# Two mixtures of experts: routing in two batches, and coefficient rows spread over the partitions through DRAM

## The chip, the cores and the metric

One NeuronCore of one Trainium2 chip runs the whole program. The metric is the device time of one execution in microseconds (us). A profiled execution also gives the start and length of every instruction on TensorE (PE; its weight loads are PEld), VectorE (DVE), ScalarE (ACT), GpSimd (POOL) and the DMA queue of SyncE (SP).

## What is computed

The input is `x`, 8 sequences of 256 tokens with 128 features. Four parts follow each other; each one adds to `x` the gated output of a block that reads a modulated layer norm of `x`: four Mamba-2 layers, a first mixture of experts, an attention of 16 heads, a second mixture. The change touches the two mixtures alone:

```python
h = _layernorm(x, axis=-1) * (1 + cb) + sb
x = x + gb * _L0_ffn_ref(h, ...)
...
# first mixture: E, K, F_EXP, F_SHARED = 16, 2, 64, 128
shared_out = jax.nn.silu(x @ shared_gate_w) * (x @ shared_up_w) @ shared_down_w
router_probs = jax.nn.softmax(x_flat @ router_w, axis=-1)
topk_probs, topk_idx = jax.lax.top_k(router_probs, K)
coeff = jnp.einsum('tk,tke->te', topk_probs, jax.nn.one_hot(topk_idx, E, dtype=x.dtype))
def expert_step(acc, ws):
    g, u, d, c = ws
    inter = jax.nn.silu(x_flat @ g) * (x_flat @ u)
    return (acc + inter @ d * c[:, None], None)
routed, _ = jax.lax.scan(expert_step, jnp.zeros((T, h), dtype=x.dtype), (gate_w, up_w, down_w, coeff.T))
return routed.reshape(b, s, h) + shared_out
# second mixture: the same with 16 experts of width 32, two shared ones of width 64,
# and the two weights divided by their sum + 1e-9
```

## The kernel before

`program` runs four stages one after the other, each in a block of its own with the engines meeting between two blocks: `mamba`, `mixture` for the first mixture (with `pr`, the beginning of the attention's projections), `attention`, `mixture` for the second, and then `store`, which writes all of `x_tok` (1 MB) to the output in one DMA.

The 2048 tokens are 16 chunks of 128 and 4 units of 512. `x_tok` holds them with the tokens on the partitions; `hT` holds the modulated norm turned, with the features on the partitions. All experts are computed for all tokens. Experts are packed into groups that fill 128 partitions: two of width 64 in the first mixture (R = 8 routed groups and one shared, G = 9), four of width 32 in the second (R = 4, G = 5). PSUM has eight banks of 128x512 floats.

The opening of `mixture` works on all 16 chunks. POOL first clears `cop` (L1436) and takes the reciprocal roots (L1439). VectorE aggregates the statistics (L1544) and writes the norm `xn` of all chunks (L1553). TensorE turns four units into four banks (L1468), ACT shifts and scales them into `hT` (L1516), and TensorE makes the logits of all 16 chunks (L1474). It then runs the gate and up products of two groups ahead (L1449) and waits. VectorE does the routing: it copies the logits (L1560), takes the largest eight (L1562), finds their places (L1568), makes one-hot rows (L1572), the weights from ACT's exponentials (L1520, L1575 to L1582), and the coefficients `oh[0]` (L1584, L1585). `split3` (L1379) cuts each into three bf16 parts, TensorE turns these (L1482), and VectorE copies them to `coT` (L1591).

Then come the steps, one for each unit and group. `gate_up` makes two 128x512 products (L1449). `coefficients` spreads the group's coefficients over the 128 partitions by a matmul with the 0/1 matrix `mo.sel` into one of two banks (L1454); the shared group has none. ACT takes the silu (L1527). VectorE's `mix` multiplies it with the up product (L1602) and by the coefficients from PSUM (L1606). `down` (L1461) accumulates into the unit's one bank, and `add` (L1614, L1620) multiplies by the gate and adds to `x_tok`, before attention also with statistics (L1623). TensorE's order in a step is

```python
coefficients(u, g); down(u, g - 1); gate_up(u, g + 1)
```

so gate and up run one group ahead and `it` has three buffers. The first three units are a hardware loop (`Fori`), the last is written out. VectorE adds a unit after the mix of the next unit's first group. In the last unit of the first mixture the attention's first projections are put between the steps: TensorE at g = 2 to 7, ACT at 3 to 8, VectorE at 0, and POOL (L1689 to L1738), which clears and lays out the attention's tensors right after the reciprocal roots. SP does nothing in a mixture but set counters.

## Time and profile before

| | before |
|---|---|
| median of 3 runs | 914.87 us (913.73 to 918.04) |
| the profiled execution's own time | 913.15 us |
| its span | 911.4 us |
| TensorE busy | 730.4 us (80%) |
| VectorE busy | 640.7 us (70%) |
| ScalarE busy | 472.0 us (52%) |
| GpSimd busy | 285.2 us (31%) |
| DMA | 11.63 MB, mean 13 GB/s |

Times of instructions count from the start of the span. The first mixture lies between 487 and 636 us, the second between 819 and 906. "Granted clock" (PEclk) is the mean share of TensorE's full 2.4 GHz that it was given in a stretch: 0.50 is 1.2 GHz. An fp32 matmul is recorded as two instructions, so one gate or up product is "x2". Rows marked `issue` name no releaser. In a timeline, instructions of one kind that follow each other closely are merged into one row with their count.

### The profile page before, as it was taken

What the parts mean: (1) busy time and instruction counts of PE and PEld (TensorE: products, weight loads), DVE (VectorE), ACT (ScalarE), POOL (GpSimd) and SP (SyncE); (2) the same over time, 40 slices, a digit from 0 to 9 for tenths busy, and PEclk for the clock granted to TensorE, in tenths of its full rate; (3) what the DMA queues carried; (4) which work ended last, traced back from release to release, by engine and by line L of the source; (5) the groups of instructions that cost most, each with busy time, mean ns of one, the idle gap of its engine ahead of it and who ended that gap; (6) DMA issues with size and microseconds to landing.
All of it is one profiled execution on the core that took longest, in us unless ns stands there. A gap on an engine that the chain in (4) does not pass through costs nothing. (4 is left out here: it accounts for less than half of the span.)

```text
span 911.4 us, 15772 instructions
## 1 busy us (share of the span) xinstructions
PE 730.4 (80%) x5395; PEld 464.7 (51%) x5453; DVE 640.7 (70%) x1504; ACT 472.0 (52%) x927; POOL 285.2 (31%) x281
## 2 busy tenths in 40 slices
PE   4278788888898888888762699998889898877896
PEld 4145455555555555555551465555445555545554
DVE  2766998999999999989867545554466666635554
ACT  2258778878777777777611112222255565543121
POOL 2518674444444554555326000022403030001000
PEclk9989999999999999999865699999599999996898
DMA  5301200000110000000000000000000000000001
GB/s 144 126 2 26 47 13 11 5 2 2 17 29 8 3 2 2 2 3 2 1 1 1 0 1 0 0 1 0 1 2 1 2 1 2 1 1 0 1 0 46
DMA packets 24835, 11.63 MB, mean 13 GB/s; under 512 B 15245, under 2 KB 22954, under 8 KB 24762
## 3 DMA queue, kind: packets, MB, share of 16 engines
q1 hardware_dynamic: 22250, 9.90, 3.9%
q10 hardware_dynamic: 2512, 0.79, 0.4%
q8 instruction: 41, 0.67, 0.3%
q14 instruction: 32, 0.26, 0.1%
HBM read 7.15 MB, written 1.05 MB: 9 GB/s over the span
## 5 line engine op out<-in xcount | busy, mean ns | idle before, releaser
L595 PE MATMUL bank<-hnT,wi_all 128*128 128x512 f32 x192 | 109.6, 683 | 19.0 <-DVE cv L1163 7.6
L2041 DVE TENSOR_REDUCE mx<-bank 128x2 f32<-128x512 f32 x128 | 83.8, 687 | 57.7 <-PE bank L1901 57.7
L1163 DVE SCALAR_TENSOR_TENSOR cv<-bank,par,cv 128x510 f32<-128x510 f32 x144 | 107.2, 745 | 23.6 <-ACT cv L894 20.2
L1193 DVE SCALAR_TENSOR_TENSOR eb<-eb,Gs 128x512 f32<-128x512 f32 x128 | 117.5, 931 | 2.9 <-DVE ms L1224 0.7
L1527 ACT ACTIVATE f_sg<-bank 128x512 f32<-128x512 f32 x56 | 33.4, 598 | 127.1 <-PE bank L1449 127.0
L1994 ACT ACTIVATE Pt<-bank 128x512 f32<-128x512 f32 x128 | 69.5, 595 | 52.7 <-PE bank L1915 52.6
L1901 PE MATMUL bank<-km,q 32*128 32x256 f32 x512 | 78.2, 422 | 21.0 <-ACT Pt L1994 13.9
L1602 DVE TENSOR_TENSOR f_it<-f_sg,bank 128x512 f32<-128x512 f32 x56 | 38.5, 687 | 72.1 <-PE bank L1449 57.5
L979 ACT ACTIVATE eb<-bank 128x512 f32<-128x512 f32 x128 | 72.7, 596 | 17.3 <-PE bank L733 17.1
L1915 PE MATMUL bank<-qm,km 32*128 32x256 f32 x512 | 74.0, 405 | 0.9 <-ACT Pt L1994 0.9
L1901 PEld LDWEIGHTS bank<-km,q 32*128 32x128 f32 x512 | 49.6, 196 | 47.9 <-issue 41.0
L1461 PEld LDWEIGHTS bank<-moe_down,f_it 128*128 128x128 f32 x448 | 59.0, 196 | 29.2 <-issue 17.6
L733 PE MATMUL bank<-eb,dtx 128*32 128x128 f32 x1024 | 49.3, 291 | 23.3 <-DVE eb L1193 20.6
L1461 PE MATMUL bank<-moe_down,f_it 128*128 128x128 f32 x448 | 62.0, 283 | 5.8 <-DVEq L1608 4.7
L1449 PE MATMUL bank<-f_hT,moe_gate 128*128 (+1 forms) x112 | 61.4, 631 | 0.0
L1449 PE MATMUL bank<-f_hT,moe_up 128*128 (+1 forms) x112 | 59.0, 609 | 0.0
L595 PEld LDWEIGHTS bank<-hnT,wi_all 128*128 128x128 f32 x192 | 34.1, 204 | 47.3 <-issue 16.6
L894 ACT ACTIVATE cv<-bank,par 128x512 f32<-128x512 f32 x64 | 50.3, 786 | 12.3 <-PE bank L595 12.2
L453 POOL TENSOR_TENSOR cv<-cv,prod 128x510 f32<-128x510 f32 (+2 forms) x48 | 54.9, 1145 | 3.7 <-ACT cv L894 1.2
L478 POOL TENSOR_TENSOR rs<-ms,mhalf 128x4 f32<-128x4 f32 x16 | 16.3, 1022 | 118.3 <-DVE ms L1224 118.3
L733 PEld LDWEIGHTS bank<-eb,dtx 128*32 128x32 f32 x1024 | 23.0, 111 | 55.8 <-DVE eb L1193 42.5
L1915 PEld LDWEIGHTS bank<-qm,km 32*128 32x128 f32 x512 | 45.7, 187 | 2.2 <-issue 2.1
(238 smaller groups left out, 1529.9 us busy)
## 6 DMA issues: line engine op xcount, KB each, us to landing
cdiag<-negsel SPq DMA_DIRECT2D x8, 256.0 KB, 2.5
cdiag<-cTs SPq DMA_DIRECT2D x128, 3.0 KB
wi_all<-in_W_in SPq DMA_DIRECT2D x1, 1164.0 KB, 10.2
x_tok<-in_x SPq DMA_DIRECT2D x4, 256.0 KB, 14.4
out_x<-x_tok SPq DMA_DIRECT2D x1, 1024.0 KB, 4.5
wo_all<-in_W_out SPq DMA_DIRECT2D x1, 512.0 KB, 8.7
moe_gate<-in_gate SPq DMA_DIRECT2D x1, 512.0 KB
moe_up<-in_up SPq DMA_DIRECT2D x1, 512.0 KB
```

Of the source, the lines that this page charges most:

```text
L453: ins = nc.gpsimd.tensor_tensor(acc[:, :, s:], acc[:, :, s:], t[:, :, :SEQ - s], ALU.add)
L595: pe.matmul(bk[:], wi_all[:, layer(m), off:off + P], hnT[m % 2][:], start=True, stop=True).then_inc(w, 1)
L733: ins = pe.matmul(PY[q][32 * r:32 * r + 32, c * P:(c + 1) * P], dtx[n % 2][:, c, h * HD:(h + 1) * HD], eb[D % EBUFS][:, r, :], start=True, ...
L979: nc.scalar.activation(eb[D % EBUFS][:].rearrange("p h t -> p (h t)"), PDk[D % 2][:], ACT.Exp).then_inc(pd_r[D % 2], 1)
L1163: ins = V.scalar_tensor_tensor(acc[:, :, s:], src[:, :, :SEQ - s], par[:, layer(m), j:j + 1], acc[:, :, s:], ALU.mult, ALU.add)
L1193: V.scalar_tensor_tensor(e[:], e[:], 1.0, Gs[n % 2][:, i // 2, None, :].to_broadcast([P, 4, CHUNK]), ALU.min, ALU.mult).then_inc(s_M, 1)
L1449: pe.matmul(bk[:], wt_[:, g, :], hT[:, u, :], start=True, stop=True).then_inc(w, 1)
L1461: ins = pe.matmul(PAcc[:, c * P:(c + 1) * P], it[g % BUFS][:, c * P:(c + 1) * P], mo.down[:, g, :], start=(g == 0 and c == 0), stop=(g == ...
L1901: return pe.matmul(PN[H % NB][:, c * SEQ:(c + 1) * SEQ], pr.q[u % 2][s][rows, off + c * P:off + (c + 1) * P], pr.km[u % 2][s][j][rows, off ...
L1915: return pe.matmul(PT[H % TB][:, c * SEQ:(c + 1) * SEQ], pr.km[u % 2][s][j][rows, off + c * P:off + (c + 1) * P], qm[s][rows, :], start=Tr ...
L1994: nc.scalar.activation(Pt[H % HALF][:].rearrange("p c t -> p (c t)"), PT[H % TB][:], ACT.Exp).then_inc(t_r[H % TB], 1)
L2041: V.tensor_reduce(mx[s][:, :, col], PN[H % NB][:].rearrange("p (c t) -> p c t", c=2), AX.X, ALU.max).then_inc(n_r[H % NB], 1)
```

## The change

Order of the groups: the shared one is now the first of each unit. The steps are numbered k = 0 to 4G - 1 over all units and written out, without loops. `PX` is one bank in which the units are turned, one after the other; the accumulator has two banks, used in turn; `PM` holds logits and turned coefficients in a fixed sequence.

Routing is done in two batches of 8 chunks. The first is in the opening; units 2 and 3 are normalised by POOL, turned at steps 1 and 2, their logits made at steps 3 and 4, and the second batch is routed by VectorE at steps 4, 5 and 6, with its coefficients turned at steps 8 and 9. The bodies of `stats`, `route`, `places` and `weights` are the operations of before on half the chunks; `split3`, `cop`, `coT` and the selection matmuls are gone.

The coefficients of a unit are turned as fp32 into 16 rows of 512, copied by ACT to `cT`, written by SP to a scratch in DRAM (32 KB), and read back by 16 DMAs, one for each expert, which lay its row over that expert's 64 or 32 partitions of `cb` (128 or 64 KB each, 2 MB or 1 MB in a unit). Two `cb` are used in turn. `mix` multiplies by `cb` from SBUF and waits for the half of the unit's loads in which its group lies. TensorE begins with ten matmuls on the identity whose results nobody reads. The second mixture stores each unit's output by itself.

```diff
-                mixture(nc, ctx, bank, shared, shared.moe0, "f0", True, pr)
+                mixture(nc, ctx, bank, shared, shared.moe0, "f0", pr=pr)
             with ExitStack() as ctx:
                 attention(nc, ctx, bank, shared, pr)
         with ExitStack() as ctx:
-            mixture(nc, ctx, bank, shared, shared.moe1, "f1", False)
-        with ExitStack() as ctx:
-            store(nc, ctx, shared, out)
+            mixture(nc, ctx, bank, shared, shared.moe1, "f1", out=out)
...
+    PGate, PUp, PX, PAcc, PM = bank[0:2], bank[2:4], bank[4], bank[5:7], bank[7]
     G, R = mo.groups, mo.routed
-    BUFS = 3
-    turns = [(G + 1) // 2, G // 2]
-    cturns = [(R + 1) // 2, R // 2]
...
-    cop = sb(f"{tag}_cop", [P, CHUNKS, P], BF16)
-    coT = sb(f"{tag}_coT", [P, UNITS, UNIT], BF16)
+    cT = sb(f"{tag}_cT", [EXPERTS, UNITS, UNIT])
+    rows = nc.dram_tensor(f"{tag}_rows", [UNITS, EXPERTS, UNIT], F32, kind="Internal").ap()
+    s_rows = sem("rows")
+    cb = [sb(f"{tag}_cb{p}", [P, R, UNIT]) for p in range(2)]
...
+    TURN_M = {key: i for i, key in enumerate((("L", 0), ("C", 0), ("C", 1), ("L", 1), ("C", 2), ("C", 3)))}
...
-        for free in (*gate_r, *up_r, *co_r, acc_r):
-            sp.sem_inc(free, FREE)
-        sp.sem_inc(s_down, BUFS)
+        def spread(u):
+
+            sp.wait_ge(s_cT, u + 1)
+            sp.dma_start(rows[u], cT[:, u, :]).then_inc(s_rows, 16)
+            if u >= 2:
+                sp.wait_ge(s_mix, (u - 1) * G)
+            sp.wait_ge(s_rows, 16 * (u + 1))
+            for j in range(R):
+                for i in range(mo.per):
+                    sp.dma_start(cb[u % 2][i * mo.f:(i + 1) * mo.f, j, :],
+                                 rows[u, mo.per * j + i, :].partition_broadcast(mo.f)
+                                 ).then_inc(s_cb[u % 2][2 * j // R], 16)
+
+        def store(u):
+
+            sp.wait_ge(s_add, u + 1)
+            sp.dma_start(out.rearrange("b (i p) d -> p (b i) d", p=P)[:, u * UC:(u + 1) * UC, :],
+                         shared.x_tok[:, u * UC:(u + 1) * UC, :]).then_inc(shared.s_out, 16)
...
+        for u in range(UNITS):
+            spread(u)
+            if out is not None and u >= 2:
+                store(u - 2)
+        if out is not None:
+            store(UNITS - 2)
+            store(UNITS - 1)
+            sp.wait_ge(shared.s_out, 16 * UNITS)
...
-        nc.gpsimd.memset(cop[:].bitcast(F32), 0.0).then_inc(s_co, 1)
-        for k, own in enumerate(COVERS):
+        for k, own in enumerate(BATCHES):
             g.wait_ge(s_var, k + 1)
             nc.gpsimd.tensor_tensor(rstd[:, own], var[:, own], shared.mhalf[:, own], ALU.pow).then_inc(s_rstd, 1)
+        g.wait_ge(s_rstd, 2)
+        for c in range(HALF, CHUNKS):
+            ins = nc.gpsimd.tensor_scalar(xn[:, c, :], shared.x_tok[:, c, :], bna[:, c, 0:1], rstd[:, c:c + 1],
+                                          ALU.subtract, ALU.mult)
+            if c % UC == UC - 1:
+                ins.then_inc(s_xn, 1)
         if pr is not None:
...
+        def turned(u):
+
+            pe.wait_ge(s_xn, u + 1)
+            need(pe, xt_r, u)
+            for c in range(UC):
+                ins = pe.transpose(PX[:, c * P:(c + 1) * P], xn[:, u * UC + c, :], shared.ident[:])
+            ins.then_inc(xt_w, 1)
...
+        def coefficients(u):
+
+            pe.wait_ge(s_oh, u // 2 + 1)
+            need(pe, pm_r, TURN_M["C", u])
+            for c in range(UC):
+                ins = pe.transpose(PM[0:EXPERTS, c * P:(c + 1) * P], oh[0][:, u * UC + c, :], shared.ident[:])
+            ins.then_inc(pm_w, 1)
+
...
+        def gate_up(k):
+
+            if k >= UNITS * G:
+                return
+            u, g, b = k // G, ORDER[k % G], k % 2
+            pe.wait_ge(xt_r, u + 1)
+            for bk, w, r, wt_ in ((PGate[b], gate_w, gate_r, mo.gate), (PUp[b], up_w, up_r, mo.up)):
+                need(pe, r, k - 1)
                 pe.matmul(bk[:], wt_[:, g, :], hT[:, u, :], start=True, stop=True).then_inc(w, 1)
 
...
-        def coefficients(u, g):
-            b = g % 2
-            pe.wait_ge(co_r[b], u * cturns[b] + g // 2 + FREE)
-            pe.matmul(PCo[b][:], mo.sel[:, g, :], coT[:, u, :], start=True, stop=True).then_inc(co_w[b], 1)
...
+        for k in range(WARM):
+            pe.matmul(PAcc[k % 2][:, 0:P], shared.ident[:], shared.ident[:], start=True, stop=True)
+        turned(0)
+        turned(1)
+        logits(0)
+        logits(1)
+        gate_up(0)
+        gate_up(1)
+        for k in range(UNITS * G):
+            if k == 0:
+                coefficients(0)
+            elif k in (1, 2):
+                turned(k + 1)
+            if k >= 1:
+                down(k - 1)
+                gate_up(k + 1)
+            if k == 1:
+                coefficients(1)
+            elif k in (3, 4):
+                logits(k - 1)
+            elif k in (8, 9):
+                coefficients(k - 6)
+            i = k - (UNITS - 1) * G
+            if i >= 0 and pr is not None:
+                if i == 0:
+                    pe.wait_ge(pm_r, len(TURN_M))
+                pr.start_tensor(pe, PM, i)
+        down(UNITS * G - 1)
 
     @block.scalar
     def _(act):
-        act.wait_ge(s_mod, 1)
-        for u in range(UNITS):
...
+        def turned_coefficients(u):
+
+            act.wait_ge(pm_w, TURN_M["C", u] + 1)
+            nc.scalar.activation(cT[:, u, :], PM[0:EXPERTS, :], ACT.Identity).then_inc(pm_r, 1)
+            act.wait_ge(pm_r, TURN_M["C", u] + 1)
+            act.sem_inc(s_cT, 1)
...
+        shifted(0)
+        shifted(1)
+        exponentials(0)
+        for k in range(UNITS * G):
+            silu(k)
+            if k < 2:
+                turned_coefficients(k)
+            if k in (1, 2):
+                shifted(k + 1)
+            elif k == 6:
+                exponentials(1)
+            elif k in (8, 9):
+                turned_coefficients(k - 6)
+            i = k - (UNITS - 1) * G
+            if i >= 0 and pr is not None:
+                pr.start_scalar(act, PM, i)
...
-        v.wait_ge(s_co, 1)
-        split3(V, link, [cop[:, :, k * EXPERTS:(k + 1) * EXPERTS] for k in range(PARTS)],
-               oh[0][:], oh[1][:]).then_inc(s_co, 1)
-        for k in range(2):
-            v.wait_ge(s_cow, k + 1)
-            V.tensor_copy(coT[:, 2 * k:2 * k + 2, :].rearrange("p u t -> p (u t)"),
-                          PCo[k][:].bitcast(BF16)).then_inc(s_coT, 1)
-        ch.end()
...
+        def mix(k):
+
+            u, g, b, t = k // G, ORDER[k % G], k % 2, it[k % BUFS]
+            v.wait_ge(up_w, k + 1)
+            v.wait_ge(gate_r, k + 1)
+            need(v, s_down, k - BUFS + 1)
+            V.tensor_tensor(t[:], sg[b][:], PUp[b][:], ALU.mult).then_inc(up_r, 1)
+            v.wait_ge(up_r, k + 1)
+            if g == R:
+                v.sem_inc(s_mix, 1)
+            else:
+                v.wait_ge(s_cb[u % 2][2 * g // R], 16 * mo.per * R // 2 * (u // 2 + 1))
+                V.tensor_tensor(t[:], t[:], cb[u % 2][:, g, :], ALU.mult).then_inc(s_mix, 1)
+
+        def add(u):
+
+            v.wait_ge(s_down, (u + 1) * G)
+            for b in range(2):
+                ins = V.tensor_tensor(res[:, 2 * b:2 * b + 2, :],
+                                      PAcc[u % 2][:, 2 * b * DM:(2 * b + 2) * DM].rearrange("p (c d) -> p c d", d=DM),
+                                      mo.gate_bc[:, 2 * u + b, None, :].to_broadcast([P, 2, DM]), ALU.mult)
+            ins.then_inc(acc_r, 1)
+            v.wait_ge(acc_r, u + 1)
+            x = shared.x_tok[:, u * UC:(u + 1) * UC, :]
+            V.tensor_tensor(x, x, res[:], ALU.add).then_inc(s_add, 1)
+            if pr is not None:
+                v.wait_ge(s_add, u + 1)
+                for c in range(u * UC, (u + 1) * UC):
+                    V.bn_stats(shared.bns[:, c, :], shared.x_tok[:, c, :])
+
...
+        stats(BATCHES[0])
+        V.tensor_scalar(shift[:, 0, :], mo.mod[:, 4, :], 1.0, None, ALU.add)
+        V.tensor_scalar(shift[:, 1, :], mo.mod[:, 3, :], 0.0, None, ALU.add).then_inc(s_mod, 1)
...
+        stats(BATCHES[1])
...
+        route(0)
+        places(0)
+        weights(0)
+        for k in range(UNITS * G):
+            mix(k)
+            u, i = k // G, k % G
+            if i == 0 and u >= 1:
+                add(u - 1)
+            if k == 4:
+                route(1)
+            elif k == 5:
+                places(1)
+            elif k == 6:
+                weights(1)
+            if u == UNITS - 1 and pr is not None:
+                pr.start_vector(v, PM, i)
+        add(UNITS - 1)
 
 
 def need(eng, sem, n):
```

## Rows read from the trace of the kernel before

**Rows 1.** Windows by stage: stretch, length, busy (count) of five engines, clock, DMA share, GB/s

```profile
487.00:530.00 43.00, 24.14 (x95) 17.39 (x97) 28.11 (x108) 7.42 (x13) 14.88 (x21) 0.60 0.00 1
530.00:605.00 75.00, 72.56 (x321) 43.65 (x325) 38.37 (x64) 18.10 (x28) 0.00 (x0) 1.00 0.00 0
```

**Rows 2.** Timeline, first mixture, steady stretch: start, us, engine, line, operation, [idle before]

```profile
541.10 1.02 PE L1449 MATMUL bank<-f_hT,moe_gate 128*128 x2
...
543.19 0.69 DVE L1602 TENSOR_TENSOR f_it<-f_sg,bank 128x512 f32<-128x512 f32 x1 [1.42 <-PE bank L1449]
...
543.92 1.02 PE L1449 MATMUL bank<-f_hT,moe_gate 128*128 x2
...
546.53 1.02 PE L1449 MATMUL bank<-f_hT,moe_gate 128*128 x2
546.79 1.28 ACT L1527 ACT_TABLE_LOAD   x1 [1.21 <-DVE f_it L1602]
```

**Rows 3.** Timeline of VectorE, unit's additions: two turns of each mixture

```profile
550.76 0.76 DVE L1614 TENSOR_TENSOR f_res<-bank,bc 128x256 f32<-128x256 f32 x2 [0.44 <-DVE f_it L1606]
...
604.21 0.76 DVE L1614 TENSOR_TENSOR f_res<-bank,bc 128x256 f32<-128x256 f32 x2 [0.44 <-DVE f_it L1606]
...
864.05 0.76 DVE L1614 TENSOR_TENSOR f_res<-bank,bc 128x256 f32<-128x256 f32 x2 [0.43 <-DVE f_it L1606]
...
893.12 0.76 DVE L1614 TENSOR_TENSOR f_res<-bank,bc 128x256 f32<-128x256 f32 x2 [0.42 <-DVE f_it L1606]
```

**Rows 4.** Timeline of the first mixture's opening

```profile
487.24 0.38 DVE L1544 BATCH_NORM_AGGREGATE f_bna<-bns_next 128x2 f32<-128x6 f32 x4 [0.31 <-PEq L47]
...
491.53 11.14 DVE L1553 TENSOR_SCALAR f_xn<-x_tok,f_bna,f_rstd 128x128 f32<-128x128 f32 x12 [1.12 <-POOL f_rstd L1439]
491.68 1.02 ACT L1516 ACTIVATE f_hT<-bank,f_shift 128x256 f32<-128x256 f32 x2 [18.36 <-PE bank L1468]
492.00 3.55 POOL L1692 MEMSET Vp<- 128x2048 f32 x2
...
502.72 1.12 PE L1468 MATMUL bank<-ident,f_xn 128*128 128x128 f32 x4 [4.05 <-DVE f_xn L1553]
...
503.63 6.85 PE L1474 MATMUL bank<-moe_router,f_hT 128*128 128x16 f32 x32
...
529.79 1.02 PE L1449 MATMUL bank<-f_hT,moe_gate 128*128 x2
```

**Rows 5.** Timeline of the second mixture's opening

```profile
818.88 0.38 DVE L1544 BATCH_NORM_AGGREGATE f_bna<-bns_next 128x2 f32<-128x6 f32 x4 [0.31 <-PEq L56]
...
823.22 3.17 DVE L1553 TENSOR_SCALAR f_xn<-x_tok,f_bna,f_rstd 128x128 f32<-128x128 f32 x12 [1.12 <-POOL f_rstd L1439]
...
834.30 0.42 DVE L1560 COPY f_lg<-bank 128x256 f32<-128x256 f32 x1 [7.92 <-PE bank L1474]
...
843.43 0.29 DVE L1381 CAST f_cop<-f_oh 128x256 bf16<-128x256 f32 x1
...
854.40 1.02 PE L1449 MATMUL bank<-f_hT,moe_gate 128*128 x2
```

**Rows 6.** SP's timeline; a window; DMA issues: KB each, us to landing

```profile
36.63 5.12 SPq L306 DMA_DIRECT2D cdiag<-negsel  x8
...
40.00:50.00 10.00, 7.89 (x20) 4.23 (x21) 5.93 (x18) 4.62 (x15) 4.54 (x5) 1.00 0.36 132
...
cdiag<-negsel SPq DMA_DIRECT2D x8, 256.0 KB, 2.5
...
out_x<-x_tok SPq DMA_DIRECT2D x1, 1024.0 KB, 4.5
...
dbc<-in_D SPq DMA_DIRECT2D x1, 16.0 KB, 14.0
```

**Rows 7.** Two lines by source: durations ns min/median/max, first and last start

```profile
L1193 DVE SCALAR_TENSOR_TENSOR eb<-eb,Gs x128: 679/685/2845, 77.7 to 465.3; 128x512 f32<-128x512 f32 x128
...
L1352 POOL TENSOR_SCALAR at_xn<-x_tok,at_bna,at_rstd x4: 789/797/799, 608.8 to 611.2; 128x128 f32<-128x128 f32 x4
```

More of the change, by code:

```diff
@@ L1517, in _ @@
                                            ACT.Identity, bias=shift[:, 1, s:s + 1], scale=shift[:, 0, s:s + 1])
-            ins.then_inc(s_hT, 1)
-        act.wait_ge(s_lg, 1)
-        nc.scalar.activation(ex[:], ex[:], ACT.Exp).then_inc(s_ex, 1)
-        def silus(u, last):
-            for g in range(G):
-                b = g % 2
-                act.wait_ge(gate_w[b], u * turns[b] + g // 2 + 1)
-                act.wait_ge(up_r[b], u * turns[b] + g // 2 + FREE)
-                nc.scalar.activation(sg[b][:], PGate[b][:], ACT.Silu).then_inc(gate_r[b], 1)
-                if last and pr is not None:
-                    pr.start_scalar(act, PM, g)
@@ L1537, in _, with stats @@
         V = nc.vector
-        first_links = len(COVERS) + 15 + (4 if mo.norm else 0)
-        ch = Chain(v, s_chain, first_links)
+        ch = Chain(v, s_chain, 0)
         link = ch.link
         ch.start(0)
-        for k, own in enumerate(COVERS):
+        def stats(own):
             for c in range(own.start, own.stop):
@@ new lines, in places @@
+        def places(k):
+            own = BATCHES[k]
+            n = own.stop - own.start
+            for c in range(own.start, own.stop):
+                ins = V.max_index(idx[:, c, :], top[:, c, :], lg[:, c, :])
+            link(ins)
+            link(V.tensor_copy(idf[:, own, :], idx[:, own, :]))
+            for j in range(2):
+                ins = V.tensor_tensor(oh[j][:, own, :], shared.iota[:, None, :].to_broadcast([P, n, EXPERTS]),
+                                      idf[:, own, j:j + 1].to_broadcast([P, n, EXPERTS]), ALU.is_equal)
+            link(ins)
@@ new lines, in weights @@
+        def weights(k):
+            own = BATCHES[k]
+            n = own.stop - own.start
+            v.wait_ge(s_ex, k + 1)
+            link(V.tensor_reduce(z[:, own], ex[:, own, 0:EXPERTS], AX.X, ALU.add))
+            link(V.reciprocal(wt[0][:, own], z[:, own]))
+            link(V.tensor_tensor(wt[1][:, own], wt[0][:, own], ex[:, own, EXPERTS], ALU.mult))
+            if mo.norm:
+                link(V.scalar_tensor_tensor(z2[:, own], wt[0][:, own], 1e-9, wt[1][:, own], ALU.add, ALU.add))
+                link(V.reciprocal(z3[:, own], z2[:, own]))
+                for j in range(2):
+                    ins = V.tensor_tensor(wt[j][:, own], wt[j][:, own], z3[:, own], ALU.mult)
+                link(ins)
+            for j in range(2):
+                ins = V.tensor_tensor(oh[j][:, own, :], oh[j][:, own, :],
+                                      wt[j][:, own, None].to_broadcast([P, n, EXPERTS]), ALU.mult)
+            link(ins)
+            V.tensor_tensor(oh[0][:, own, :], oh[0][:, own, :], oh[1][:, own, :], ALU.add).then_inc(s_oh, 1)
@@ L1626, in _ @@
-        ch = Chain(v, s_chain, 1, first_links)
-        ch.start(0)
-        mix(0, 0, ch.link)
-        ch.end()
-        ch = Chain(v, s_chain, R + 1, first_links + 1)
-        with v.Fori(0, UNITS - 1) as u:
-            ch.start(u)
-            for g in range(1, G):
-                mix(u, g, ch.link)
-            mix(u + 1, 0, ch.link)
-            add(u, ch.link)
-            ch.end()
-        u = UNITS - 1
-        ch.start(u)
-        if pr is not None:
-            pr.start_vector(v, PM, 0)
@@ L1642, in _ @@
-        for g in range(1, G):
-            mix(u, g, ch.link)
-            if pr is not None:
-                pr.start_vector(v, PM, g)
-        add(u, ch.link)
+        route(0)
[14 more added lines that the diff above has]
+                pr.start_vector(v, PM, i)
@@ L2095, in _ @@
                 unit_in(p // UNIT_SLOTS + 1)
-def store(nc, ctx, shared, out):
-    s_out = ctx.enter_context(nc.semaphore("s_store"))
-    block = ctx.enter_context(nc.Block())
-    @block.sync
-    def _(sp):
-        sp.dma_start(out.rearrange("b (i p) d -> p (b i) d", p=P), shared.x_tok[:]).then_inc(s_out, 16)
-        sp.wait_ge(s_out, 16)
 class Chain:
```

190 lines of the change are left out of this document (57 added, 133 removed).

## The prediction

> **What bounds the kernel now.** I read the page first, then the windows by stage, then the timeline inside a stage, since the change touches only the two mixtures. Each mixture has two stages. In its steady stretch TensorE is busy 72.56 of 75 us at granted clock 1.00, with VectorE at 38.37: TensorE's own instructions set the pace. In its opening, 43 us in the first mixture, TensorE is busy 24.14 us at granted clock 0.60, mostly the 1.2 GHz level: a serial chain sets the pace there [rows 1].
>
> The steady step runs from one gate matmul to the next: 541.10 to 543.92, 2.82 us with a selection matmul, and 543.92 to 546.53, 2.61 us in the step without one. VectorE waits 1.42 us for the gate and up products before each mix [rows 2]. At the turn of a unit this breaks: two units of the first mixture take 604.21 - 550.76 = 53.45 us against 2 x (8 x 2.825 + 2.61) = 50.42, two of the second 29.07 against 2 x 13.91 = 27.82 [rows 3]. There the loop reloads the ACT table (1.28 us, rows 2) and the single accumulator bank waits for VectorE's addition.
>
> The opening of the first mixture goes from 487.24 to 529.79, where the third gate/up pair after the two run ahead begins (42.6 us). In it 12 normalisations on VectorE took 11.14 us, beside memsets on POOL; the logits of all four units 6.85; then the routing of all 16 chunks [rows 4]. The second mixture has the same landmarks 35.5 us apart, and its routing chain, from the copy of the logits to the first cast of the split, takes 843.43 - 834.30 = 9.1 us [rows 5].
>
> **The change, term by term.** All terms are against the profiled execution, 913.15 us (span 911.4); that is 1.7 below the median of the runs, 914.87, so I add 1.7 at the end.
>
> 1. *Selection matmuls out.* 32 + 16 of them, each 2.825 - 2.61 = 0.215 us of TensorE's step [rows 2]. Three per mixture fall in the opening and are counted there; 42 x 0.215 = **-9.0**. VectorE's multiply now has both inputs in SBUF; I keep its 0.69 us, and it has 1.42 us of idle to hide in.
>
> 2. *Turns.* The loops are written out, the accumulator gets a second bank, and the shared group (no multiply) comes first in a unit, when VectorE adds the last unit. VectorE then needs about 0.7 + 1.5 (addition) + 0.9 (statistics) + 1.4 = 4.5 us in two steps of 5.2. So the excess of rows 3 goes: 3.0 + 1.25 = **-4.3**. If the cover fails, zero.
>
> 3. *Opening.* The new chain to that same gate/up pair: statistics of half, rsqrt, four normalisations, about 3.5 us; two units turned and shifted through one bank, each 1.12 us of transposes and 1.02 of ACT [rows 4], serial, with ten warm-up matmuls before them, 4.5; the rest of two units' logits, 3 us at the low clock (6.85 / 2, partly beside the shifts): 11 us. The routing of 8 chunks: of 9.1 us [rows 5], the per-chunk operations (MAX8, index search) halve, and so about do the wide ones; I take 6. Coefficient transposes, ACT copy and the hop to SP 1.7. Then comes what the trace never shows: 32 KB to DRAM, waited for, and 16 loads of 64 or 128 KB, of which 8 must land before the first routed mix. The nearest row is `cdiag<-negsel`: eight loads of 256 KB issued in 5.12 us, 0.64 each, landing 2.5 after issue, and the queue moved 132 GB/s averaged over a 10 us window at DMA share 0.36, so over 350 GB/s while busy [rows 6]. By it the write costs 2.5 and the first eight loads 7 x 0.64 + 2.5 = 7.0. Then the multiply, down and the pair at the low clock after this idle, 3.1. Sum 31.3, against 42.6 and 35.5: 11.3 and 4.2, together **-15.5**. The old normalisations lost 8 us in the first mixture: the same 12 took 3.17 us in the second, where POOL was idle [rows 5]. That is in the 42.6 and explains why the first gains more.
>
> 4. *POOL beside VectorE.* POOL now normalises units 2 and 3 (8 x 0.80 = 6.4 us, rows 7) and only then does the 11 us of memsets and products of the next stage, so in the first mixture these lie beside VectorE's routing instead of its normalisation. An SBUF-SBUF operation of VectorE took 685 ns, but 2845 at worst beside POOL [rows 7]; the normalisations lost 8 us [rows 4, 5]. Ends 0 and 8; I take **+3**, as the routing's operations are short and mostly meet POOL's short ones. The rule "SBUF — State Buffer" (Trainium skill, section "SBUF: two separate sides") makes this a lock: a VectorE operation with two SBUF inputs is blocked only by a GpSimd operation that reads SBUF. By it memsets would block none of those, and the eight two-input operations of a routing would each wait for at most one normalisation. That is an estimate by that page of up to +3 in each mixture.
>
> 5. *Work moved into the steady stretch.* Logits of units 2 and 3 (half of 6.85 us, at twice the clock: 1.7), one unit's transposes 0.56, coefficient transposes of units 2 and 3 1.1: 3.4 us of TensorE per mixture, where nothing covers it, **+6.8**. The lower end is half, if the turns leave room.
>
> 6. *Second routing on VectorE at steps 4 to 6.* About 1.6, 1.9 and 1.6 us (2.3 with the second mixture's normalisation of weights) on top of 1.45 of mixing in a 2.61 us step, with 0.9 us of slack before a down is late; plus ACT's change to the exponential table and back, 2 x 1.28. In the second mixture step 5 also holds the addition. I take 1.0 and 2.2: **+3.2**, ends 0 and 7. Queued behind it are the mixes, for which TensorE waits.
>
> 7. *Coefficients of unit 2 in the second mixture.* They are turned at step 8 and needed at step 11, 5.9 us later. Chain: 0.3 + 0.7 + 2.5 (write) + 7.0 (loads) = 10.5, minus 5.9, minus 0.9 slack: **+3.7**, ends 0 and 5. In the first mixture step 19 needs them: hidden. Unit 1's loads queue on SP behind unit 0's (16 x 0.64 = 10 us) and the write, 17 us; mixing comes to them at about 20: hidden, barely.
>
> 8. *End.* The 1 MB store lands in 4.5 us [rows 6]; the last quarter, at negsel's 2.5 for 256 KB, saves 2.0. The last group is now a routed one: +0.7 for its multiply. **-1.3**.
>
> Sum: -9.0 - 4.3 - 15.5 + 3 + 6.8 + 3.2 + 3.7 - 1.3 = -13.4. 913.15 - 13.4 + 1.7 = **901.4**.
>
> **Rivals.**
> *A, everything covers (0.17).* Stalls of 4, the routing of 6 and the lateness of 7 are absorbed, 5 at half: another -13.3, about 888. For it: the pipeline has three buffers, and issues could cost less than 0.64 for half the partitions.
> *B, given back (0.09).* Term 4 at 8, 6 at 7, 7 at 5 and turns not gained: 5 + 3.8 + 1.3 + 4.3 = 14.4 given back, about 916, no change.
> *C, slower: the loads are slow (0.14).* Each load reads one 2 KB row of DRAM 64 (or 32) times, and no row here shows this. A unit's 2.1 MB must land in 23.5 us, 89 GB/s, in the first mixture; 1.05 MB in 13.05 us, 80 GB/s, in the second. Above that only the openings suffer. The small broadcast `dbc<-in_D` landed after 14.0 us for 16 KB, though behind other transfers [rows 6], which is about 1 GB/s; it is the bad end. At 50 GB/s a unit takes 42 and 21 us, the mixtures 4 x 18.5 + 4 x 8 = 106 us more: above 1000. The break-even with the time before is 12.6 MB in 13.4 + 146 us, near 80 GB/s. Against it: negsel, and the bulk loads. A rule speaks on its side: "DMA: Bandwidth & Descriptors" (Trainium skill, "Rules for kernel authors") says to coalesce, as under 64 KB one pays mostly overhead; its fixed 2 us per transfer (section on one DMA's anatomy), if it did not overlap, would be an estimate of 37 and 34 us for 16 loads, and of some 140 us more than the forecast. The eight negsel loads at 0.64 us each show that it overlaps.
>
> **How the numbers follow.** The forecast has 0.6. A measurement tells about 0.5% (4.6 us) from no change. Faster 0.6 + 0.17 = 0.77, same 0.09, slower 0.14. The range takes in A's 888 and B's 916; C lies outside, and a little below A. The likeliest case's own range is 893 to 908.
>
> **What would show it.** The steady step at 2.61 us with no selection matmul; two units of the first mixture 47 to 48 us apart; the first routed multiply about 28 us after the mixture's start, waited for on a DMA; the loads' issue at about 0.6 us and landing about 2.5; a wait on a DMA at step 11 of the second mixture; VectorE stretched beside POOL from 495 to 512 us. The prediction is wrong if multiplies wait for DMAs throughout (C), or if the routing in steps 4 to 6 costs over 7 us.

## The result: 888.14 us, and the profile after

The changed kernel took 888.14 us (median of 4 runs, 886.22 to 889.5), beside 914.36 us of the kernel before on the same chip: a ratio of 0.9704, 95% interval 0.9671 to 0.9737, 26 to 27 us faster. The forecast was 901.4, 13.4 us faster, so the time came 13.3 us below it and the gain was twice the one forecast. The likeliest case's own range, 893 to 908, does not hold it; it is rival A's time, at the lower end of the whole range. The profiled execution took 888.93 us (span 887.2).

| stage (us) | before | after | change | forecast |
|---|---|---|---|---|
| start of the first mixture | 487.24 | 489.23 | +2.0 | 0 |
| first mixture, opening (to the gate multiply that ends it in [rows 4]) | 42.55 | 27.40 | -15.2 | -8.3 (with term 4) |
| first mixture, from there to its last addition | 104.89 | 101.51 | -3.4 | -4.8 |
| second mixture, opening (to the same, [rows 5]) | 35.52 | 27.28 | -8.2 | -4.2 |
| second mixture, from there to its last addition | 51.63 | 55.99 | +4.4 | +6.0 |
| from there to the end | 5.4 | 2.6 | -2.8 | -2.0 |

So the stretches behind the openings came within 1.6 us of the forecast each. Between these two executions 24.2 us were gained, 10.8 more than forecast, and the openings hold 6.9 and 4.0 of that. The attention took 1.0 us less. (The +2.0 ahead of the first mixture is no part of the change: over the runs below that start lay between 484.4 and 491.6, the code ahead of it being the same.)

The windows by stage of the kernel after, with the columns of [rows 1]:

```profile
489.00:517.00 28.00, 17.40 (x89) 13.13 (x90) 12.03 (x69) 8.54 (x15) 20.20 (x28) 0.87 0.23 69
...
545.00:600.00 55.00, 53.34 (x246) 33.50 (x246) 32.99 (x64) 12.97 (x22) 6.37 (x6) 1.00 0.23 71
```

TensorE still sets the pace in the steady stretch (53.34 of 55 us, clock 1.00). The loads move 71 GB/s beside it and hold up nothing. The opening stays a chain, but its clock is 0.87 where it was 0.60.

The timeline of the steady stretch after (start, us, engine, line, operation, idle before):

```profile
551.64 1.02 PE L1499 MATMUL bank<-f_hT,moe_gate 128*128 128x512 f32 x2
...
553.56 0.69 DVE L1657 TENSOR_TENSOR f_it<-f_sg,bank 128x512 f32<-128x512 f32 x1 [1.20 <-PE bank L1499]
554.25 1.02 PE L1499 MATMUL bank<-f_hT,moe_gate 128*128 128x512 f32 x2
554.28 0.69 DVE L1663 TENSOR_TENSOR f_it<-f_it,f_cb 128x512 f32<-128x512 f32 x1
```

Every step is 2.61 us, as [rows 2] had it only without a selection multiply; the coefficient multiply with both inputs in SBUF keeps its 0.69 us. VectorE's timeline at the turns, which answers [rows 3]:

```profile
564.89 0.76 DVE L1669 TENSOR_TENSOR f_res<-bank,bc 128x256 f32<-128x256 f32 x2 [0.20 <-PE bank L1508]
...
588.38 0.75 DVE L1669 TENSOR_TENSOR f_res<-bank,bc 128x256 f32<-128x256 f32 x2 [0.20 <-PE bank L1508]
...
840.51 0.76 DVE L1669 TENSOR_TENSOR f_res<-bank,bc 128x256 f32<-128x256 f32 x2
...
857.63 0.76 DVE L1669 TENSOR_TENSOR f_res<-bank,bc 128x256 f32<-128x256 f32 x2
```

A unit of the first mixture is 588.38 - 564.89 = 23.49 us, nine steps of 2.61: the turn costs nothing. In the second mixture the unit that carries the second routing takes 17.12 us against five steps of 2.61, 13.05: 4.1 more. The opening of the first mixture after, which answers [rows 4]:

```profile
489.23 3.90 PE L1513 MATMUL bank<-ident 128*128 128x128 f32 x20 [6.86 <-PEq L47]
...
496.56 6.38 POOL L1454 TENSOR_SCALAR f_xn<-x_tok,f_bna,f_rstd 128x128 f32<-128x128 f32 x8
...
497.63 1.10 PE L1499 MATMUL bank<-f_hT,moe_gate 128*128 128x512 f32 x2
...
500.77 0.20 DVE L1625 CAST f_idf<-f_idx 128x64 f32<-128x64 uint32 x1
...
502.97 0.29 DVE L1649 TENSOR_TENSOR f_oh<-f_oh 128x128 f32<-128x128 f32 x1
...
503.44 3.55 POOL L1754 MEMSET Vp<- 128x2048 f32 x2
...
504.62 0.36 SPq L1422 DMA_DIRECT2D f_rows<-f_cT  x1
...
506.23 10.29 SPq L1428 DMA_DIRECT2D f_cb<-f_rows  x16
...
514.02 0.69 DVE L1663 TENSOR_TENSOR f_it<-f_it,f_cb 128x512 f32<-128x512 f32 x1 [7.97 <-DMA f_cb<-f_rows]
...
514.77 2.08 PE L1508 MATMUL bank<-moe_down,f_it 128*128 128x128 f32 x8 [4.76 <-DVE f_it L1663]
...
516.63 1.91 PE L1499 MATMUL bank<-f_hT,moe_gate 128*128 128x512 f32 x2
```

Logits done at 8.4 us, the coefficient rows sent at 15.4, the write landed at 17.0, the first coefficient multiply at 24.8 (the longest single wait: VectorE idle for 7.97 us, for the loads), the landmark at 27.4. After TensorE's 4.76 us of idle the down and gate multiplies take twice their time (2.08 and 1.91 for 1.05 and 1.02): the 1.2 GHz level. POOL normalises until its memsets begin at 502.88, just as VectorE's routing ends. The second mixture's opening, which answers [rows 5], and its wait for unit 2's coefficients:

```profile
811.67 2.05 PE L1499 MATMUL bank<-f_hT,moe_gate 128*128 128x512 f32 x2
...
819.20 0.31 SPq L1422 DMA_DIRECT2D f_rows<-f_cT  x1
...
820.77 7.26 SPq L1428 DMA_DIRECT2D f_cb<-f_rows  x16
...
825.99 0.69 DVE L1663 TENSOR_TENSOR f_it<-f_it,f_cb 128x512 f32<-128x512 f32 x1 [5.35 <-DMA f_cb<-f_rows]
...
861.13 0.69 DVE L1663 TENSOR_TENSOR f_it<-f_it,f_cb 128x512 f32<-128x512 f32 x1 [1.42 <-DMA f_cb<-f_rows]
...
861.87 1.16 PE L1508 MATMUL bank<-moe_down,f_it 128*128 128x128 f32 x8 [1.17 <-DVE f_it L1663]
```

And the page's DMA issues (KB each, us from issue to landing), which answer [rows 6]:

```profile
f_cb<-f_rows SPq DMA_DIRECT2D x64, 128.0 KB, 3.0
f_cb<-f_rows SPq DMA_DIRECT2D x64, 64.0 KB, 2.0
...
out_x<-x_tok SPq DMA_DIRECT2D x4, 256.0 KB, 2.4
```

### The profile page after: what moved, and what is told of

Read it like the earlier page. It is cut to its first block and busy times, and to the rows that moved or that the text cites. A ratio compares the mean times of both kernels' runs of the same rounds, so it can differ in the third digit from the quotient of the medians.

```text
span 887.2 us, 15545 instructions
## 1 busy us (share of the span) xinstructions
PE 717.6 (81%) x5399; PEld 459.9 (52%) x5445; DVE 626.5 (71%) x1504; ACT 477.3 (54%) x937; POOL 297.0 (33%) x295
## 5 line engine op out<-in xcount | busy, mean ns | idle before, releaser
L977 ACT ACTIVATE eb<-bank 128x512 f32<-128x512 f32 x128 | 72.8, 596 | 15.2 <-PE bank L731 14.7
L1499 PE MATMUL bank<-f_hT,moe_gate 128*128 128x512 f32 x112 | 60.8, 626 | 0.0
L1499 PE MATMUL bank<-f_hT,moe_up 128*128 128x512 f32 x112 | 58.7, 606 | 0.0
## 6 DMA issues: line engine op xcount, KB each, us to landing
wi_all<-in_W_in SPq DMA_DIRECT2D x1, 1164.0 KB, 10.3
```

What stands on the lines that cost most here:

```text
L977: nc.scalar.activation(eb[D % EBUFS][:].rearrange("p h t -> p (h t)"), PDk[D % 2][:], ACT.Exp).then_inc(pd_r[D % 2], 1)
L1499: pe.matmul(bk[:], wt_[:, g, :], hT[:, u, :], start=True, stop=True).then_inc(w, 1)
```

## The experiments

The ratios below are to the kernel before, timed beside each (914.6 to 916.2 us). "Mixtures" gives the length of the first and second, from first instruction to last addition, in the profiled execution: 147.44 and 87.15 before, 128.91 and 83.27 after. They are single executions, and differ by a microsecond or so on their own: the second mixture is the same code in the changed kernel and in "that wait alone" below, and took 83.27 and 82.03.

### Pricing the steady terms on the kernel before

**Loops written out, nothing else.**

```
-        with pe.Fori(0, UNITS - 1) as u:
+        for u in range(UNITS - 1):
```

(and the same for ScalarE and VectorE)

> The kernel before, with the loops over units 0 to 2 on TensorE, ScalarE and VectorE written out; nothing else is changed. It prices the second term alone (the turns, 4.3 us). Theory: 910 to 912 us, a gain of 3 to 5 us, the excess of the turns gone. Rival (the excess belongs to the units' change of buffers and sums, which stay): 913.5 to 915.5 us.

Measured: 909.47 us, ratio 0.9947 (0.9926 to 0.9967), 4.9 us; mixtures 143.38 and 86.18, 5.0 us less. A unit of the first is 572.43 to 597.64, 25.21 us, which is 8 x 2.825 + 2.61. That is a little more than the theory's 3 to 5, and term 2 (4.3) stands. It comes from the loops alone: the accumulator's single bank, which the prediction blamed too, was as before. In the kernel before ScalarE loads its table anew at 546.79, 573.75, 860.09 and 874.73, written out at none of these turns. That is not all of it: the way out of the first mixture's loop, without such a load, still made a unit 26.49 us for 25.21. Which part of a turn costs the rest is open.

**Selection multiplies of 16 columns.**

```
-            pe.matmul(PCo[b][:], mo.sel[:, g, :], coT[:, u, :], ...)
+            pe.matmul(PCo[b][:, 0:16], mo.sel[:, g, :], coT[:, u, 0:16], ...)
```

> The kernel before, with each selection multiply of the first and second mixture computing 16 columns of its bank instead of 512; the other 496 coefficients of a row are left out, so the output is not the reference's. It prices the first term of the forecast alone (the selection multiplies were put at 9.0 us on the path, 0.26 us for each of the routed groups). Theory: TensorE bounds the steady steps of the kernel before, and the time falls by 8 to 11 us, to 904 to 907. Rival (the steady steps wait for VectorE or ScalarE, the multiplies ran in their shadow, and the gain of the first mixture comes from its opening and its turns alone): less than 3 us, 912 to 915.

Measured: 912.33 us, ratio 0.9976 (0.9958 to 0.9995): 2.2 us, the rival's number and far from the theory's 8 to 11. The timeline of TensorE's steps with such a multiply:

```profile
537.25 0.17 PE L1454 MATMUL bank<-f_coT,moe_sel 128*128 x1
...
538.25 1.02 PE L1449 MATMUL bank<-f_hT,moe_gate 128*128 x2
...
540.98 1.02 PE L1449 MATMUL bank<-f_hT,moe_gate 128*128 x2
```

The step is 2.73 us, half way from 2.82 to 2.61: a multiply with 3% of the columns keeps half the price. And eight such steps save 0.8 us, but a unit shrank only from 26.72 to 26.2. The experiment did not remove what it meant to remove, and the turn of the loop seems to have hidden part of the rest. So it was repeated without the loops and with whole multiplies left out.

**Two selection multiplies a unit, loops written out.**

```
-            pe.matmul(PCo[b][:], mo.sel[:, g, :], coT[:, u, :], ...).then_inc(co_w[b], 1)
+            if g < 2:
+                pe.matmul(PCo[b][:], mo.sel[:, g, :], coT[:, u, :], ...).then_inc(co_w[b], 1)
+            else:
+                pe.sem_inc(co_w[b], 1)
```

> The kernel before with its loops written out, and of each unit's selection multiplies only the first two made; the later groups use the coefficients that these left in the two banks, which leaves out the other groups' coefficients and changes the output. It removes 32 selection multiplies. Theory: each is 0.215 us of TensorE's step and TensorE sets the pace, so 32 of them take 6.9 us off the written-out kernel's 909.5: 902 to 904 us, the steps at 2.61 us. The run with 16 columns (2.9 us gained, its steps at 2.72, but a unit only 0.3 us shorter) is then read as half the cost staying and the loops' turn taking back most of the rest. Rival (the turn or VectorE gives it back here too): 906 to 909.

Measured: 904.58 us, ratio 0.9891 (0.9862 to 0.9920), 5.1 us under the written-out kernel by the ratios and 0.6 above the theory's range; mixtures 138.84 and 84.69, 6.0 less. A unit, in VectorE's timeline:

```profile
573.59 0.76 DVE L1617 TENSOR_TENSOR f_res<-bank,bc 128x256 f32<-128x256 f32 x2 [0.24 <-DVE f_it L1609]
...
597.72 0.76 DVE L1617 TENSOR_TENSOR f_res<-bank,bc 128x256 f32<-128x256 f32 x2 [0.24 <-DVE f_it L1609]
```

24.13 for 25.21 us, 0.18 for each of six multiplies. The rival (nothing comes through) falls; term 1's 0.215 each was 0.16 to 0.19, so the 42 multiplies are worth 7 to 8 us, not 9.

### What made the opening short

**No warm-up multiplies.** `WARM = 10` becomes `WARM = 0` in the changed kernel.

> The changed kernel without the ten warm-up multiplies at the head of each mixture. Theory W (they give the early logits): the stretch from the start of a mixture to the end of its first logits was forecast at 11 us and came at 8.4 us in the first mixture, with TensorE at the full clock; without them it should go back to 10 to 11 us there and to about 11 in the second, the gate and up multiplies of units' first groups at the slow clock as well: 890 to 893 us, 2 to 5 over the changed kernel. Rival (the clock does not matter for the opening, whose time is VectorE's and ScalarE's): within 1 us of 888, the logits ready at 8.4 us as before.

Measured: 895.11 us, ratio 0.9784 (0.9751 to 0.9816), 7.3 us over the changed kernel, where theory W had 2 to 5; mixtures 134.05 and 83.24. In the first mixture the logits were done at 10.3 us, as W said: 1.9 us. In the second the warm-ups give nothing (10.44 without, 10.35 with them), since unit 1's logits run at the low clock with them too (1.89 us). The first mixture lost 5.1. What more there is stands in the timeline of its routing:

```profile
500.41 2.06 PE L1499 MATMUL bank<-f_hT,moe_gate 128*128 128x512 f32 x2
...
503.44 4.34 DVE L1625 CAST f_idf<-f_idx 128x64 f32<-128x64 uint32 x1
503.63 0.15 POOL L1751 MEMSET pick<- 128x72 f32 x1
503.72 0.52 POOL L1752 MEMSET wqk<- 128x512 f32 x1
...
504.19 3.54 POOL L1754 MEMSET Vp<- 128x2048 f32 x2
507.81 0.53 DVE L1627 TENSOR_TENSOR f_oh<-iota,f_idf 128x128 f32<-128x128 f32 x2
```

VectorE's conversion, 0.20 us in the changed kernel, was issued 0.2 us ahead of POOL's memsets, while POOL still normalised, and ended when the last of them did. In the changed kernel it comes 2.1 us ahead of the memsets. Of the 5.9 us by which the opening grew (33.3 for 27.4), W explains 1.9, a stall the rest.

**The same, POOL's preparations later.**

```
+            g.wait_ge(s_mix, 2)
             pr.start_gpsimd(g)
```

> The changed kernel without warm-up multiplies, as the run that took 895.1 us, and POOL's preparations for the attention begin only after the second product of the mixture. In that run the logits came 2.4 us later and one conversion of VectorE took 4.34 us, not 0.20, beside POOL's memsets. Theory P (the memsets hold VectorE's small operations, and the changed kernel escapes that by a fraction of a microsecond): the conversion is back at 0.2 us and the time at 890 to 892, 3 to 5 us under the run without warm-ups. Rival (POOL's work costs the same wherever it lies, since it then meets the products with coefficients): 894 to 896 us.

Measured: 891.23 us, ratio 0.9752 (0.9711 to 0.9793); first mixture 129.63, 4.4 us shorter. The conversion took 0.30 us. Theory P holds. POOL's memsets then lay beside the mixes of the steady stretch, and these kept 0.69 us; POOL's later products, which read SBUF, stretched one to 1.64.

**That wait alone, on the changed kernel.**

> The changed kernel with POOL's preparations after the second product, and nothing else. Theory P: in the changed kernel they fell into the gap in which VectorE waits for the loads, so moving them saves nothing there and costs what they hold up in the steady steps, 0 to 1 us: 888 to 889.5 us; the 3.8 us that the same move gained on the kernel with finer waits came from a collision that the earlier loads had made. Rival (the preparations cost every version of the opening 2 us or more): 884 to 886.

Measured: 886.76 us (883.82 to 892.89), ratio 0.9692 (0.9661 to 0.9722), the changed kernel's within the intervals (the median lies between the two forecasts, 884 to 886 and 888 to 889.5); first mixture 128.98 for 128.91. The rival's 2 us or more in the mixture did not come: POOL's preparations already lay in VectorE's wait for the loads.

**Units 2 and 3 normalised by VectorE.** The loop of L1453 to L1457 moves from POOL to VectorE, ahead of its first routing.

> The changed kernel, but VectorE, not POOL, normalises units 2 and 3, before its first routing; POOL's memsets for the attention then begin earlier and lie beside the first routing of the first mixture. Theory P (the forecast's +3 us for POOL beside VectorE did not come because the normalisation kept POOL's long memsets off the routing): the routing stretch of 5.4 us in the first mixture grows by 2 to 5 us on top of the 8 operations of about 0.2 us that VectorE has more; the second mixture, with no memsets, changes by at most 1.6 us: 890 to 896 us. Rival (POOL's memsets never hold up operations that read PSUM or small tiles): 887 to 890 us, the routing stretch unchanged.

Measured: 895.36 us, ratio 0.9798 (0.9758 to 0.9837), 8.6 over the changed kernel; first mixture 135.90 (+7.0), second 83.19 (no change), where POOL has no memsets. The first's timeline beside POOL:

```profile
494.54 5.32 DVE L1687 TENSOR_SCALAR f_xn<-x_tok,f_bna,f_rstd 128x128 f32<-128x128 f32 x8 [1.75 <-POOL f_rstd L1451]
...
501.21 2.38 POOL L1775 TENSOR_TENSOR wg<-wproj,bc 128x1024 f32<-128x1024 f32 x1
502.58 1.05 DVE L1619 CAST f_idf<-f_idx 128x64 f32<-128x64 uint32 x1
503.55 2.33 POOL L1776 TENSOR_TENSOR gb<-bp,bc 128x1024 f32<-128x1024 f32 x1
503.67 2.56 DVE L1621 TENSOR_TENSOR f_oh<-iota,f_idf 128x128 f32<-128x128 f32 x2
```

The eight normalisations took 2.14 in the second mixture; the conversion takes 0.20 and the comparisons 0.49 where POOL is out of the way: 6.1 us of stall. POOL's long memsets (495.01 to 498.70) hold up only the normalisations, by 3.2 us. The conversion and the comparisons met its two products, when the memsets were over; the comparisons, with two inputs in SBUF, began 0.1 us after the second of them. So POOL does hold up VectorE, as theory P said, but half of it is not the memsets' doing.

**Both routing batches in the opening** (on top of the kernel just told, the steps at k = 1 to 9 moved ahead of the first group).

> As the kernel with the normalisation on VectorE, and besides both routing batches done in the opening, ahead of the first group: the change without its batching, written out and with the loads from DRAM kept. Theory B (the batching takes the second half of transposes, logits and routing, 4 to 7 us, out of each opening and pays back about 3 us later in each mixture): 892 to 900 us, 3 to 8 us over the kernel with the normalisation on VectorE alone, and each opening longer by 5 to 9 us. Rival (VectorE bounds the steady steps, so that its routing work costs the same wherever it is done): within 1.5 us of the kernel with the normalisation on VectorE.

Measured: 896.1 us, ratio 0.9798 (0.9765 to 0.9832), the same as without it, where theory B had 3 to 8 us more; mixtures 135.73 and 83.57 for 135.90 and 83.19. The openings are longer by 3.0 and 6.8 us (37.49 and 33.90 for 34.48 and 27.08), and the steady stretches shorter by as much. The rival's number holds: this batch of work, VectorE's and TensorE's together, costs the same in either place. It also prices what the second batch costs behind the opening: 3.2 us in the first mixture and 6.4 in the second, of which some 1.4 is the wait for unit 2's loads (1.53 us in the run before, 0.15 here).

### The wait for the loads

**Finer waits.** Units 0 and 2 get four semaphores in place of two: group 0, group 1, the rest of the first half, the second half.

```
+    part = [[0, 1] + [2] * (R // 2 - 2) + [3] * (R // 2), [0] * (R // 2) + [1] * (R // 2)]
...
-                                 ).then_inc(s_cb[u % 2][2 * j // R], 16)
+                                 ).then_inc(s_cb[u % 2][part[u % 2][j]], 16)
```

> The changed kernel, but units 0 and 2 wait with a semaphore of its own for the coefficient rows of group 0, of group 1, of groups 2 to R/2-1, and of the second half, where the changed kernel waits for half of a unit's loads before the first multiply. Theory L (the opening waits for the issue of eight loads, 0.64 us each in the first mixture and 0.45 us in the second): the first multiply with coefficients comes 3.8 us (six loads fewer) earlier in the first mixture and 1.8 us (four fewer) in the second; part of it is given back by the waits for the next groups (the second half's rows come no earlier), so 883 to 886 us. Rival (what is waited for is one load's time from issue to landing, whatever is queued behind it): the first multiply moves by less than 1 us, 887 to 889 us.

Measured: 883.54 us, ratio 0.9655 (0.9615 to 0.9695), 4.5 us under the changed kernel; mixtures 127.44 and 79.33. VectorE's first wait for loads is 3.99 us for 7.97, and 3.49 for 5.35. Theory L holds. But the first mixture is only 1.5 us shorter. In this execution its logits were at the low clock (gate at 9.61 us, not 8.40), and the first multiply now runs into a product of POOL's:

```profile
512.38 2.34 POOL L1777 TENSOR_TENSOR gb<-bp,bc 128x1024 f32<-128x1024 f32 x1
512.50 2.77 DVE L1664 TENSOR_TENSOR f_it<-f_it,f_cb 128x512 f32<-128x512 f32 x1 [3.99 <-DMA f_cb<-f_rows]
...
515.33 2.07 PE L1509 MATMUL bank<-moe_down,f_it 128*128 128x128 f32 x8 [2.86 <-DVE f_it L1664]
```

**Finer waits, POOL later.** Both edits together.

> The changed kernel with the finer waits of the run that took 883.5 us, and POOL's preparations begin only after the second product. In that run the first product with coefficients took 2.77 us, not 0.69, beside a product of POOL's. Theory P: that product is back at 0.69 us, TensorE's gap ahead of the second down multiplies shrinks from 2.9 us to under 1 us and its clock does not fall; POOL's work meets the steady steps, where VectorE has about 1.2 us of 2.61 to spare, and costs at most 1 us there: 879.5 to 882.5 us. Rival (what is saved in the opening is lost in the steady steps, one stall for another): 882.5 to 885 us.

Measured: 879.68 us, ratio 0.9620 (0.9572 to 0.9669); mixtures 122.58 and 79.32, the first 4.9 us shorter than with finer waits alone; 1.2 of that is the logits' clock (gate at 8.40 us again, not 9.61), which the edit does not touch. The same rows:

```profile
510.68 0.69 DVE L1665 TENSOR_TENSOR f_it<-f_it,f_cb 128x512 f32<-128x512 f32 x1 [3.88 <-DMA f_cb<-f_rows]
...
511.43 1.16 PE L1510 MATMUL bank<-moe_down,f_it 128*128 128x128 f32 x8 [0.68 <-DVE f_it L1665]
...
517.54 2.35 POOL L1777 TENSOR_TENSOR wg<-wproj,bc 128x1024 f32<-128x1024 f32 x1
...
517.67 2.77 DVE L1665 TENSOR_TENSOR f_it<-f_it,f_cb 128x512 f32<-128x512 f32 x1
```

TensorE waits 0.68 us for 4.76 and keeps its clock; the collision now falls in a steady step, whose slack takes most of it. The edit that gained nothing alone gains about 3 us here.

**Dummies in the gap.** Twelve dummy multiplies ahead of the second down, on the changed kernel.

> The changed kernel with twelve more dummy multiplies of 128 columns on TensorE while it waits for the first coefficients from DRAM (4.8 us idle, after which the down and gate multiplies of one step took 2.08 and 1.91 us, the 1.2 GHz level, not 1.05 and 1.02). Theory: they keep the clock, and both openings end about 2 us earlier in the first mixture and 0 to 1 in the second: 885.5 to 887.5 us. Rival (the dummies delay the multiply or the loads set the time anyway): 888 to 889.

Measured: 886.84 us (883.69 to 891.34), ratio 0.9688 (0.9657 to 0.9718), not told apart from the changed kernel. They keep the clock: down 1.16 and gate 1.02 us, and multiply to gate 1.74 us for 2.61. But this execution had its logits at the low clock in spite of the warm-ups (gate at 10.05 us, not 8.40) and lost there what it gained here. Whether the edit is worth its 0.9 us over many executions stays open.

**Dummies among the transposes**, five after unit 0's and one between the logits, on top of finer waits and POOL later.

> The kernel that took 879.7 us (finer waits, POOL's preparations later), with five dummy multiplies between the transposes of units 0 and 1 and one between their logits. In the second mixture the logits of unit 1 took 1.89 us, not 1.06, after TensorE's short waits for ScalarE. Theory: the logits are ready 0.8 us earlier in the second mixture, in the first nothing changes where the clock was granted already: 878.5 to 880 us. Rival (dummies queued ahead of the transposes delay them by as much): 880 to 882 us.

Measured: 879.42 us (877.64 to 882.36), ratio 0.9620 (0.9585 to 0.9654), the same as without. The mechanism shows (the second mixture's gate at 9.40 us for 10.13, unit 1's logits 1.06 us for 1.89, its length 78.39 for 79.32), but 0.9 us is below what the ratio resolves, and below what one execution's length does. Finer waits and POOL later, with these dummies or without, are the best version here, 0.9% under the changed kernel by the ratios.

## Why the prediction had the way right and the size wrong

The direction, the mechanisms and rival C's failure (no multiply in the steady stretch waits for a load except unit 2's) came as argued. The size was off by 13 us by the medians and by 10.8 between the profiled executions, and the steps that failed are terms 3 and 4: the price of the opening's chain, and the stall beside POOL.

**Term 3, the opening, -15.5: with term 4 it measured -23.4.** The chain was put at 31.3 us and took 27.4 and 27.3, 3.9 and 4.0 less:

| piece (us) | forecast | first mixture | second mixture |
|---|---|---|---|
| to the end of the logits | 11 | 8.4 | 10.3 |
| routing and the hop to SP | 7.7 | 7.0 | 7.5 |
| write to DRAM | 2.5 | 1.6 | 1.6 |
| first loads | 7.0 | 7.8 | 5.2 |
| multiply to landmark | 3.1 | 2.6 | 2.6 |

The largest piece is another one in each mixture. In the first it is the logits, 2.6 us: the forecast ran them at the low clock of [rows 4], though the change brings ten multiplies to raise it; without these they come at 10.3. In the second it is the loads, 1.8 us: the forecast issued every load at negsel's 0.64 us, where loads to 32 partitions took 7.26 / 16 = 0.45; those to 64 partitions took 10.29 / 16 = 0.64, as forecast. (The loads to 32 partitions are also half the bytes, so no run says which of the two counts.) The rest is rounding up and the write.

**Term 4, POOL beside VectorE, +3: measured 0.** The mechanism is real, but its place was misjudged. POOL's normalisation and memsets were expected to stretch the routing; the routing was over 0.4 us after the memsets began (502.97 + 0.29 against 502.88), and its conversion had run 2.1 us before. That was the luck of the order: delayed by the 1.9 us of the warm-ups it paid 4.1 for that one operation. The forecast set a price where the question was one of order: what VectorE executes at the moment when POOL's memsets or products start. The rule of "SBUF — State Buffer" (Trainium skill, section "Who interferes with whom") was read by half. The prediction took from it that memsets would block no operation with two SBUF inputs. That is what the traces show: such products stayed at 0.69 us beside memsets, and took 2.77 beside a POOL product that reads SBUF. The same section has VectorE operations in a 2-port mode contend with GpSimd as well, and counts casts and `tensor_scalar` among those that can enter one. That half bore on this kernel: beside memsets the conversion took 4.34 us for 0.20, and the normalisations 5.32 for 2.14, though no row shows the mode itself. It does not cover all that was seen, however: in the changed kernel the conversion ran in its 0.20 us inside one of POOL's normalisations (500.46 to 501.26). The estimate of up to +3 for two-input operations that wait for POOL's normalisations did not come either: two of the first routing's took 0.30 for 0.17 and 0.64 for 0.49. (Eight waits of up to 0.80 us would also have been 6.4, not 3.)

**Terms 1 and 2, -9.0 and -4.3.** Alone they measure 7 to 8 and 4.9. Right, the first a little high.

**Terms 5, 6 and 7, +6.8, +3.2, +3.7.** With the multiplies and turns of terms 1 and 2, they were to leave -4.8 and +6.0 after the openings and left -3.4 and +4.4. The run with both batches in the opening takes them apart in part. Without the turned coefficients, which stayed where they were, the forecast had 2.3 + 1.0 = 3.3 us for the second batch behind the first opening, and 3.2 were measured; behind the second 2.3 + 2.2 + 3.7 = 8.2, and 6.4 were measured. So terms 5 and 6 are about right, and term 7 is too high: the lateness of unit 2's coefficients is a wait of 1.42 us on VectorE and 1.17 on TensorE in the changed kernel, and between none and 1.53 on VectorE in the other versions. The write took 1.6 and not 2.5, and the loads were issued faster. (For unit 1's loads the term's own rows give 10.2 + 2.5 + 7.0 = 19.7 us, not 17; nothing waited for them.)

**Term 8, -1.3.** The store's last quarter saves 2.8, not 2.0; the 0.7 for the routed last group lies in the stretch before it.

**Rival A** had the number, 888, but for reasons that mostly did not hold: work moved behind the opening was not absorbed (both batches in the opening cost the same), only the stalls and two thirds of the lateness were. That it named the time was luck.

**Rival C** drew the fixed 2 us of a transfer from a section on transfers that GpSimd issues ("DMA: Bandwidth & Descriptors" in the Trainium skill, section "Anatomy of one DMA — SWDGE (gpsimd) path"). SP's loads here landed 2.0 and 3.0 us after their issue, but were issued every 0.45 and 0.64 us, so that time overlapped.

## What to carry to other kernels

Cost a serial chain piece by piece against the nearest row, and ask of each piece what the change itself does to it (here the clock, and the width of a load): the two openings together were 7.9 us high, and with the 3 us for POOL that is the whole error between the profiled executions. Where two engines can hold each other up, ask which operations meet, and shift one by 2 us in thought: a kernel that is faster by luck of order loses 4 us to an edit elsewhere, and an edit that gains nothing alone (POOL later) gains about 3 us once another (finer waits) has moved work into the collision. When work is only moved from a chain to a stretch whose engine is full, expect it back in full, and let the first multiply wait only for the rows that it reads.

## What the runs showed of the hardware

- A VectorE conversion within SBUF that was issued while POOL normalised lasted not until that POOL instruction ended but through four memsets behind it (503.44 to 507.78): the one that waits can lose to several in a row. Inside a normalisation alone it took its 0.20 us. Two-input comparisons that were issued 0.1 us after a POOL product took 2.56 us for 0.49.
- A selection multiply with 16 columns in place of 512 took 0.17 us for 0.38 and saved 0.1 of its 0.215 us in the step.
- A load that reads one 2 KB row of DRAM for 64 partitions is issued every 0.64 us and lands after 3.0; for 32 partitions 0.45 and 2.0. Sixteen of the first moved 2.1 MB in about 13 us. The 32 KB write to DRAM was waited for 1.6 us after its issue.
- The same ten warm-up multiplies had unit 1's logits in the first mixture at the high clock (1.06 us) in six of eight profiled executions here, and not in two (finer waits; dummies in the gap), whose first gate multiply came at 9.61 and 10.05 us for 8.40. In the second mixture none of the seven without more dummies had it (1.72 to 1.89 us).
- In the kernel before, a turn of the units' loop cost 1.3 to 1.7 us in the first mixture (units of 26.49 and 26.96 us for 25.21), and ScalarE loaded its activation table again at two of the three turns; written out, neither is seen.
